# The last expert's last five tiles are taken out of graph 2's edge loop and done behind its last sums, with their bias added by TensorE and their bank emptied by ScalarE

### What is the reference?

```python
msg = h[src] * alpha[:, :, None]                       # graph 2: gather by src
agg = segment_sum(msg, dst, num_segments=M) + b_gat    # scatter by dst
scores = _layernorm(agg, ln_gamma, ln_beta).reshape(M, HEADS, NUM_EXPERTS).mean(1)
topk_s, topk_i = jax.lax.top_k(scores, 2)
w = jax.nn.softmax(topk_s, axis=-1)
out = 0
for ei in range(4):                                    # D = 256, hidden 512
    g = jnp.where(topk_i == ei, w, 0.0).sum(-1)
    hh = gelu(x @ W1[ei] + b1[ei])                     # "up"
    out = out + g[..., None] * (hh @ W2[ei] + b2[ei])  # "down"
x = x + out
```

### What does the change do?

`LAST_BLOCK = 50` cuts blocks 50 and 51 of 52 (expert 3, tiles 44 to 47 and tile 48) out of the FFN order of the loop. Their up matmuls for tiles 44 to 47 stand in the first four slots of the first round behind the last gather round; the ups of tile 48, then the five down tiles, stand in the very last slot, behind the last sums. For these five tiles a fifth matmul (identity times the broadcast bias) adds the bias, and ScalarE copies the bank to SBUF, counted by a new semaphore `a_y`. The wait for all down tiles (`p_dn`) ahead of the Y loads is unchanged.

```diff
--- before.py
+++ after.py
@@ -306,7 +306,8 @@
         def wait_y(e, n):
 
             k = n % NY
-            e.wait_ge(v_y, len(downs))
+            e.wait_ge(v_y, MAIN)
+            e.wait_ge(a_y, len(downs) - MAIN)
             e.wait_ge(l_y2[k], (16 if k < NW else 48) * (n // NY + 1) + y_base[k])
 
 
@@ -377,7 +378,7 @@
 
         l_w1, l_y = sems("l_w10 l_w11"), sems("l_y0 l_y1 l_y2")
         p_up, a_gel, p_dn, v_y = sems("p_up a_gel p_dn v_y")
-        s_sc, a_sc, v_out, l_o = sems("s_sc a_sc v_out l_o")
+        s_sc, a_sc, v_out, l_o, a_y = sems("s_sc a_sc v_out l_o a_y")
         l_yr = sems("l_yr0 l_yr1 l_yr2 l_yr3 l_yr4 l_yr5")
 
 
@@ -454,14 +455,24 @@
                     yield [("down", bi, j)]
 
             yield from up(0)
-            for bi in range(len(blk)):
-                ups, dns = list(up(bi + 1)) if bi + 1 < len(blk) else [], list(down(bi))
+            for bi in range(LAST_BLOCK):
+                ups, dns = list(up(bi + 1)) if bi + 1 < LAST_BLOCK else [], list(down(bi))
                 while ups or dns:
                     yield from ups[0:2] + dns[0:1]
                     ups, dns = ups[2:], dns[1:]
                 if blk[bi][1] == 12 and blk[bi][0] + 2 < 4:
                     yield [("weights", blk[bi][0] + 2)]
 
+        def late_order():
+            for bi in range(LAST_BLOCK, len(blk)):
+                for f in range(4):
+                    yield [("up", bi, f, 0), ("up", bi, f, 1)]
+                if bi > LAST_BLOCK:
+                    yield [("down", bi - 1, j) for j in range(groups[blk[bi - 1][1]][1])]
+            yield [("down", len(blk) - 1, j) for j in range(groups[blk[-1][1]][1])]
+
+        LAST_BLOCK = 50
+        late_steps = list(late_order())
         ffn_steps = list(ffn_order())
         NFILL2 = 4 * CH * ROUNDS
         taken = [PRE2 + n * (len(ffn_steps) - PRE2) // NFILL2 for n in range(NFILL2 + 1)]
@@ -469,12 +480,18 @@
 
         def ffn_at(n):
 
-            return [op for s in ffn_steps[taken[n]:taken[n + 1]] for op in s] if n >= 0 else []
+            if n < 0:
+                return []
+            if n >= NFILL2:
+                k = n - NFILL2
+                return late_steps[k] if k < 4 else [op for s in late_steps[4:] for op in s] if k == 8 * CH - 1 else []
+            return [op for s in ffn_steps[taken[n]:taken[n + 1]] for op in s]
 
         downs = {}
         for bi, (_, gi) in enumerate(blk):
             for j in range(groups[gi][1]):
                 downs[(bi, j)] = len(downs)
+        MAIN = downs[(LAST_BLOCK, 0)]
         last_down = {bi: downs[(bi, groups[gi][1] - 1)] for bi, (_, gi) in enumerate(blk)}
         stores, slot_of = {}, {}
         ny = 0
@@ -664,7 +681,7 @@
             for n in range(NY):
                 if n == NW - 1:
                     sp.wait_ge(main2["p_sm"], DONE2)
-                    sp.wait_ge(v_y, len(downs))
+                    sp.wait_ge(v_y, MAIN)
                 if n == NY - 1:
                     sp.wait_ge(v_mg, 1)
                 yload(n)
@@ -851,6 +868,11 @@
                     a.wait_ge(p_dn, last_down[bi - 2] + 1)
                 a.activation(hh[:, bi % 2, f, 0:nt * 128], pbank[b][:, 0:nt * 128], ACT.Gelu,
                              bias=b1c[:, ei, f:f + 1]).then_inc(a_gel, 1)
+            if op[0] == "down" and op[1] >= LAST_BLOCK:
+                _, bi, j = op
+                n = downs[(bi, j)]
+                a.wait_ge(p_dn, n + 1)
+                a.copy(xT[:, groups[blk[bi][1]][0] + j, 0:D], pbank[(4, 7)[n % 2]][:, 0:D]).then_inc(a_y, 1)
 
         def a_edges2(a, m, lo, hi, base, fill, tag):
             regs = [a.alloc_register(f"acr{tag}_{k}") for k in range(W2)]
@@ -1356,12 +1378,17 @@
                 ei, gi = blk[bi]
                 n, w = downs[(bi, j)], ei % 2
                 b = (4, 7)[n % 2]
-                if n >= 2:
+                if n >= MAIN + 2:
+                    pe.wait_ge(a_y, n - MAIN - 1)
+                elif n >= 2:
                     pe.wait_ge(v_y, n - 1)
                 for f in range(4):
                     if j == 0:
                         pe.wait_ge(a_gel, 4 * bi + f + 1)
-                    t = pe.matmul(pbank[b][:, 0:D], hh[:, bi % 2, f, j * 128:j * 128 + 128], W2s[:, w, f, :], start=f == 0, stop=f == 3)
+                    t = pe.matmul(pbank[b][:, 0:D], hh[:, bi % 2, f, j * 128:j * 128 + 128], W2s[:, w, f, :], start=f == 0,
+                                  stop=f == 3 and n < MAIN)
+                if n >= MAIN:
+                    t = pe.matmul(pbank[b][:, 0:D], ident[:, :], b2B[:, ei, :], start=False, stop=True)
                 t.then_inc(p_dn, 1)
 
         def p_edges2(pe, m, lo, hi, base, fill):
```

### What did one profiled run look like?

The page is one execution under the profiler, slowest core; times in us unless marked ns, Lnnn a source line. Parts: engine busy times, 40 slices in busy tenths (PEclk is TensorE's granted clock), DMA queues, the critical chain, the costliest instruction groups (busy, mean ns, idle before and its releaser), DMA issues.

```text
span 2246.7 us, 36259 instructions
## 1 busy us (share of the span) xinstructions
PE 1858.0 (83%) x10396; PEld 1202.5 (54%) x10396; DVE 1715.2 (76%) x4885; ACT 875.9 (39%) x2295; POOL 1555.0 (69%) x1721
## 2 busy tenths in 40 slices
PE   6578875788888788888667779999998999999928
PEld 5444444455555555555445556665555655655527
DVE  5699999999999999999679925666555655565578
ACT  4511112244444344443146534444443444344315
POOL 0777777777777777777755457777777777777720
PEclk9789998899999999999888769999999999999969
DMA  7444444444444444444630013333233322322148
GB/s 215 141 123 123 128 126 132 129 128 124 128 129 128 124 129 130 124 127 124 196 117 6 6 38 79 74 80 86 67 73 86 74 71 61 72 39 40 33 144 318
DMA packets 147771, 239.99 MB, mean 107 GB/s; under 512 B 39654, under 2 KB 79252, under 8 KB 147572
## 3 DMA queue, kind: packets, MB, share of 16 engines
q0 software_dynamic: 58624, 116.81, 22.2%
q1 hardware_dynamic: 88948, 120.82, 17.2%
HBM read 203.79 MB, written 33.72 MB: 106 GB/s over the span
## 4 chain that ended last, share of the span: by engine, by line
PE 34%; DVE 26%; POOL 16%; issue 15%; DMA 6%; DVEq 2%; ACT 1%; ACTq 0%; SPq 0%
PE pb L1350 10%; PE pb L1364 10%; DVE x_sb L2491 5%; POOL Gb L769 4%; PE pb L1446 3%; POOL early L723 3%; POOL tab L723 2%; DVE Gb L1659 2%; DMA Gb<-table,home 2%; POOL home L723 2%; POOL home L769 2%; DVE big L1623 2%; PE pb L1337 2%; PE pb L1524 2%; PE pb L1151 2%
## 5 line engine op out<-in xcount | busy, mean ns | idle before, releaser
L769 POOL DMA_INDIRECT Gb<-table,home x400 | 414.4, 1036 | 121.7 <-issue 102.5
L1364 PE MATMUL pb<-Gb,early 128*128 128x256 f32 x1568 | 394.1, 395 | 47.1 <-DVE home L2564 33.4
L1350 PE MATMUL pb<-big,Gb 128*128 128x512 f32 (+1 forms) x832 | 412.8, 611 | 10.5 <-DVE home L1783 9.6
L1337 PE MATMUL pb<-x_sb 128*128 128x394 bf16 x1024 | 298.9, 337 | 83.8 <-DVE x_sb L2491 79.5
L1364 PEld LDWEIGHTS pb<-Gb,early 128*128 128x128 f32 x1568 | 288.3, 193 | 134.4 <-DVE home L2564 44.1
L2491 DVE TENSOR_SCALAR x_sb<-iota,x_sb 128x394 bf16<-128x394 f16 x1024 | 343.7, 385 | 0.0
L852 ACT ACTIVATE early<-pb,b1c 128x512 f32<-128x512 f32 (+1 forms) x208 | 137.8, 662 | 399.1 <-PE pb L1350 398.7
L723 POOL DMA_INDIRECT home<-table,idx x224 | 219.8, 981 | 87.4 <-issue 64.3
L723 POOL DMA_INDIRECT tab<-table,idx x224 | 217.4, 971 | 68.3 <-issue 63.7
L1446 PE MATMUL pb<-Gb,Sall 128*128 128x264 f32 x800 | 245.5, 408 | 17.1 <-DVE Gb L1659 17.0
L842 ACT ACTIVATE x_sb<-pb 128x512 f16<-128x512 f32 x256 | 153.0, 598 | 272.3 <-PE pb L1329 271.9
(11 more groups left out here) (455 smaller groups left out, 3451.9 us busy)
## 6 DMA issues: line engine op xcount, KB each, us to landing
Sall<-dlT SPq DMA_DIRECT2D x180, 256.0 KB, 4.0
Y<-home SPq DMA_DIRECT2D x72, 256.0 KB
x_sb<-in_x_dram SPq DMA_DIRECT2D x8, 1536.0 KB, 15.7
Gb<-table,home POOLq DMA_INDIRECT x400
early<-Y SPq DMA_DIRECT2D x8, 768.0 KB, 7.2
out_dram<-x_sb SPq DMA_DIRECT2D x24, 256.0 KB
Gb<-Y SPq DMA_DIRECT2D x6, 768.0 KB, 10.6
Gb<-in_L_ffn_W_dram SPq DMA_DIRECT2D x8, 512.0 KB, 7.1
```

The costliest lines, as they stand in the source:

```text
L769: g.indirect_dma_start(out=G1[i % 4][:, k, :], out_offset=None, in_=g1.table, in_offset=bass.IndirectOffsetOnAxis(ap=g1.idx[:, c:c + 1], a ...
L1337: pe.matmul(pbank[5 + 2 * w][:, 0:HW], A, Bv[n], start=j % HB == 0, stop=j % HB == HB - 1).then_inc(p_pl, 1)
L1350: t = pe.matmul(pbank[b][:, 0:nt * 128], W1s[:, w, k, f * 128:f * 128 + 128], xT[:, t0:t0 + nt, k * 128:k * 128 + 128], start=k == 0, stop ...
L1364: t = pe.matmul(pbank[b][:, 0:D], hh[:, bi % 2, f, j * 128:j * 128 + 128], W2s[:, w, f, :], start=f == 0, stop=f == 3)
```

### What were the times without the change?

| | |
|---|---|
| time, median of 3 | 2252.46 us |
| profiled execution | 2248.46 us, span 2246.7 us |
| TensorE busy, granted clock | 1858.0 us (83%), 0.937 |
| VectorE, ScalarE, GpSimd busy | 1715.2, 875.9, 1555.0 us |
| graph 2's gathers (L723 POOL) | 656, 0.944 us median, first 1311.3, last 2148.1 us |
| idle before those gathers, 1320 to 2150 us | 0.3 us at the longest |
| last down tile of the FFN | its matmuls start at 2144.58 us |
| stretch 2100 to 2120, of 20 us | PE busy 19.20, DVE 11.29, ACT 8.30, POOL 15.12, PE clock 1.00 |
| stretch 2160 to 2180, of 20 us | PE 0.98, DVE 15.45, ACT 0.69, POOL 0, PE clock 0.50 |
| stretch 2200 to 2220, of 20 us | PE 20.00, DVE 20.00, ACT 14.22, DMA 393 GB/s |

### Did it help?

New time over old: 1.0028, so close to no change.

The changed kernel takes 2259.63 us (median of 22 runs) against 2255.29 us for the kernel before (22 runs): a ratio of 1.0028, 95% interval 1.0018 to 1.0037, that is 0.28% slower, 4 to 8 us. Single executions of one kernel differ by several us: the profiled one before took 2248.46 us, 6.8 us less than its median, the changed one 2257.80 us, 1.8 us less, so not all of the 9.0 us between the spans is the change's.

A forecast was written before the change was run, and what follows sets the result against it. GpSimd's gathers were taken to pace the loop, which gains almost nothing; behind it a late gate or DMA without slack each give the same 3 to 5 us more. Forecast 2256.5 us, within 2249 and 2264.

The forecast's parts named there:

- The loop gains nothing, since the gathers pace it: Graph 2's edge loop: 656 GpSimd gathers, one per 1.25 us, end near 2149 whatever TensorE does; almost no gain.
- The strongest rival of the forecast: Loop: TensorE paces it, tail up to 20 us earlier, about 2238 us; faster by over 0.3% was given 0.09.
- The wide ups delay the sums by about 1 us: Just behind the loop: four wide up pairs, 7.5 us, ahead of sums VectorE wants some 7 us after it; about 1 us lost.
- The matmuls behind the last sums (tile 48's ups, the five down tiles, the bias) end some 17.6 us behind the begin of these sums: Behind the last sums, begun at 2164.4: roughly 14 us of matmuls plus 2 us at the low clock, ending near 2182.
- The gate comes 3 to 5 us later: Ahead of the output: ScalarE's copies precede its Square, at 2179.6 before, so the gate and output start 3 to 5 us late.
- The output is bound by the DMA, 3.2 us behind, which needs 65 us from the first load on: Output stage: Y loads start near 2182; about 26 MB at 400 GB/s until about 2248, 3.2 us behind the old course by 2206.
- A later gate and the later DMA are two ways to the same 3 to 5 us, and not a sum: End of the kernel: the late gate and the late Y loads each give 3 to 5 us more.

The follow-up runs named there:

- that without the rest: Changed kernel without tile 48's ups and the last five down tiles, Y loads waiting for the last wide Gelu: 2257.89 us, ratio 1.0004 to the kernel before.
- the new hand-over alone: Changed kernel with the FFN order of before; for the last five tiles TensorE still adds the bias and ScalarE empties the bank: 2254.27 us, ratio 0.9996.

### Why was the prediction right, and which terms were off?

The main cause of the 0.28% is that the matmuls put behind the last sums end late, and the loads of Y (the stored expert results) wait for the last of them. The loads start 32.3 us behind the last gather instead of 1.5 us ahead of it, the DMA has lost its head start of ten loads (7.9 MB), and the output stage, in which it moved 382 to 405 GB/s, takes 54.4 us instead of 50.6 us; TensorE pauses in it for 5.8 us instead of 3.5 us. With the loads of the kernel before held back by as much and nothing else changed, the output stage took 56.6 us and the kernel 0.19% more (0.08 to 0.30). With the matmuls behind the last sums left out of the changed kernel, the stage took 50.2 us and the kernel 1.0004 of before (0.9993 to 1.0015).

The forecast was 4.0 us above the 2252.46 us that three runs of the kernel before had given. The change measured 4.3 us between the medians (6.2 us between the means); that the time itself came out 3.1 us above the forecast is mostly the kernel before, whose median over 22 runs is 2.8 us higher.

Point by point:

- *The loop gains nothing, since the gathers pace it.* Shown: with a quarter of the FFN left out, TensorE's busy share fell from 91 to 95% to 9 to 10% in that part of the loop, and the 656 gathers took 837.0 us, before 836.8 us. The strongest rival of the forecast, a tail that moves up by 20 us, rested on this and falls.
- *The wide ups delay the sums by about 1 us.* The trace has it: VectorE waits 0.82 us at the first reduction of the sums behind them, and between last gather and merge the changed kernel takes 0.3 us more than the one before, with the matmuls behind the last sums left out 1.3 us more. Counted from the end of VectorE's last long wait for gathers (2129.9 before, 2133.4 after), the merge comes 1.0 us later.
- *The matmuls behind the last sums (tile 48's ups, the five down tiles, the bias) end some 17.6 us behind the begin of these sums.* It took 15.7 us (2168.9 to 2184.5), the low clock at its start included: the first down tile took 2.0 us, the later ones 1.73 us and 0.43 us for the bias.
- *The gate comes 3 to 5 us later.* This term was too large, also by the forecast's own figures: an end near 2182 and a copy of 0.4 us against a Square at 2179.6 make 2.8 us. Counted from the last gather it came 1.1 us later: 0.3 us up to the merge and 0.8 us from merge to gate, because ScalarE's last copy ended only after VectorE had the operand of the Square ready (Square at 2184.8, operand at 2184.0).
- *The output is bound by the DMA, 3.2 us behind, which needs 65 us from the first load on.* It grew by 3.9 us, of which 1.1 us lie in its first two tiles at the low clock and 2.8 us behind them. VectorE's waits for Y went from 3.8 us to 7.9 us. From the first load to the last copy it took 65.5 us.
- *A later gate and the later DMA are two ways to the same 3 to 5 us, and not a sum.* In the profile 1.1 + 3.9 = 5.0 us lie between last gather and last copy, but this does not show two costs. In the kernel before with its loads held back as long, the gate was not held up (17.1 us behind the merge), and yet the last copy came 6.8 us later. So a late gate is not needed for the loss. What the 1.1 us would cost by themselves no run shows.

The Trainium skill, "DMA: Bandwidth & Descriptors", section "Where 436 GB/s comes from", says that for transfers between HBM and SBUF a limit of about 358 GB/s for each core binds, and that the fabric could take 435. In the output stage here, with one core running, loads and stores together moved at 382 to 405 GB/s over some 60 us, so the lower limit did not bind. By 358 GB/s the 25.0 MB that moved from 2184 to 2250 us would take 70 us, an estimate from the page; the trace has 66 us.

What stays open: the gathers themselves took 840.3 us in the profile of the changed kernel and 839.5 us in that without the rest, both with the thinner filling of the loop, and 836.6 to 838.3 us in the four others. One profile of each can't tell this from scatter. The kernel without the matmuls behind the last sums, which has the thinner filling too, bounds what it can be worth, about 3.4 us at most. It explains part of the 9.0 us between the two profiled spans (3.5 us), not the output stage.

### What carries over to other kernels?

Before work is moved behind the end of a loop into idle time of its engine, ask what waits for the end of that work. Here TensorE was idle for 13 us and for 25 us behind the loop, but the end of the last tile also opened the buffers for 7.9 MB of loads, and the stage behind was bound by the DMA. And an engine busy at 91 to 95% need not pace a loop: here it was the one whose instructions followed each other with nothing but a gap of 0.3 us, at a busy share of 76%.

### What was not expected of the hardware?

In the loop without expert 3's FFN TensorE, busy for 8 to 10% of the time from 1950 to 2130 us, stood at half its clock there (0.50 granted, 1.2 GHz), and its sums and lookups at that clock did not lengthen the loop. And the first two output tiles, which start at the low clock, did not take the same time in every profile: up to the end of the second tile's matmuls 5.8 us before and 6.9 us in the changed kernel (3.75 and 0.85 us for the first tile and 2.27 us for the matmuls of the second, before 3.63, 0.43 and 1.73 us). That is 1.1 us of the 3.9 us by which the output grew. It need not come from TensorE's shorter idle time ahead of the output (11 us, before 25 us): in the four other kernels it was 25 us too, and the same stretch took 7.2 us with the loads held back, 6.4 us with the new hand-over alone, and 5.6 us with the late matmuls or the FFN of expert 3 left out.
